# Banded attention: whole operand stacks on chip and scores computed in both orientations, instead of per-tile loads and transposed probabilities

## The edit

Chunks of 512 tokens are stored to DRAM as before, and each is loaded back whole (four DMAs) into `qs` and `ks`, which hold every token: heads 0 to 7 on partitions 0 to 47, heads 8 to 15 on 64 to 111, with two more rows each (MROWS). For every block of 64 tokens scores are computed with queries on partitions, for the row maxima only. The negated maxima are split in two bf16 parts (GpSimd), transposed in 32x32 squares (VectorE), written to DRAM and read back into the two spare rows of `qs` (`maxima_rows`), where rows of ones in `ks` stand against them. Scores are then computed again with keys on partitions, already less the maximum, and ScalarE's exponential writes them as the operand of the product with v. The maxima run six blocks ahead (AHEAD). The band's mask is a matmul of its own into the same PSUM region (`banded`), for both kinds of scores. v is kept whole in `vv` with keys on partitions and zeros and ones set once; the loops are unrolled. In SyncE's order the 24 DMAs of later constants, which stood behind the last tile's load, stand between the last chunk's load and the first `maxima_rows`.

```diff
+def window(b):
+    return [k for k in (b - 1, b, b + 1) if 0 <= k < NBLK and k // BPB == b // BPB]
...
+        stacks = sb("stacks", [P, 8 * TOK])
+        qs = stacks[:, 0:4 * TOK].bitcast(BF16).rearrange("p (j t) -> p j t", j=HPH)
+        ks = stacks[:, 4 * TOK:].bitcast(BF16).rearrange("p (j t) -> p j t", j=HPH)
+        ranking, hidden = stacks[:, 0:3 * TOK], stacks[:, 3 * TOK:6 * TOK]
+        vv = sb("vv", [P, NBLK, 2, 4, PAIR])
...
+            def load(c):
+                sp.wait_ge(stored[c], 16 * (len(Q_ROWS) + len(K_ROWS)))
+                for stack, dst in ((q_stack, qs), (k_stack, ks)):
+                    for r in range(HALF):
+                        sp.dma_start(dst[Q * r:Q * r + ROWS, :, CH * c:CH * (c + 1)],
+                                     stack[D // 2 * r:D // 2 * (r + 1), :, CH * c:CH * (c + 1)].rearrange("(h d) r t -> (d r) h t", h=HPH)).then_inc(stack_in[c], 16)
 
             store(0)
...
+            load(0)
+            for c in range(1, NCH):
+                store(c)
+                load(c)
 
...
+            def maxima_rows(i):
+                b = i % 2
+                sp.wait_ge(mt_ok, i + 1)
+                for k in range(2):
+                    for m in range(2):
+                        at = P * i + Q * k
+                        sp.dma_start(m_stack[:, m, at:at + Q].rearrange("r (e t) -> e r t", e=2), mt[Q * m:Q * (m + 1), b, k, :]).then_inc(max_out[b], 16)
+                sp.wait_ge(max_out[b], 64 * (i // 2 + 1))
+                for r in range(HALF):
+                    sp.dma_start(qs[Q * r + ROWS:Q * r + MROWS, :, P * i:P * (i + 1)],
+                                 m_stack[8 * r:8 * (r + 1), :, P * i:P * (i + 1)].rearrange("(w g) m t -> w (g m) t", w=2)).then_inc(max_in[i % 4], 16)
+            for i in range(NT):
+                maxima_rows(i)
 
...
+            step(nc.gpsimd.memset(vv[:].rearrange("p b c g w -> p (b c g w)"), 0.0))
+            pairs = vv[:].rearrange("p b c g w -> p (b c g) w")
+            for m in range(2):
+                ins = nc.gpsimd.memset(pairs[Q * m:Q * (m + 1), :, VW * m + DH:VW * (m + 1)], 1.0)
+            step(ins)
+            ins = nc.gpsimd.memset(mp[:], 0.0)
+            ins.then_inc(vv_clear, 1)
...
+            def maxima_parts(i):
+                b = i % 2
+                part = mp[:, b].rearrange("p k (r w g) -> p k r w g", r=4, w=2)[:, :, 0:2]
+                pool.wait_ge(neg_ok, 4 * (i + 1))
+                if i >= 2:
+                    pool.wait_ge(mt_ok, i - 1)
+                nc.gpsimd.tensor_copy(part[:, :, :, 0, :], negm[:, b]).then_inc(mp_hi, 1)
+                pool.wait_ge(mp_hi, i + 1)
+                nc.gpsimd.tensor_tensor(part[:, :, :, 1, :], negm[:, b], part[:, :, :, 0, :], ALU.subtract).then_inc(mp_ok, 1)
+            for i in range(NT):
+                maxima_parts(i)
+            pool.wait_ge(on_ok, NT)
+            for z in (delta, bt, ct):
+                ins = nc.gpsimd.memset(z, 0.0)
+            step(ins)
             pool.wait_ge(consts, 16 * N_CONST)
...
+            def probs(b):
+                keys = window(b)
+                cols = slice(Q * (keys[0] - b + 1), Q * (keys[-1] - b + 2))
+                for c in range(2):
+                    u = 2 * b + c
+                    act.wait_ge(sT_done, u + 1)
+                    if c == 0 and b >= 4:
+                        act.wait_ge(pv_done, b - 2)
+                    for r in range(HALF):
+                        got = bank[4 + (2 * u + r) % 3][:, 0:2 * KEYS].rearrange("p (g k) -> p g k", g=2)
+                        nc.scalar.activation(prT[:, b % 4, c, 2 * r:2 * (r + 1), cols], got[:, :, cols], ACT.Exp).then_inc(exp_ok, 1)
...
             for c in range(NCH):
                 act.wait_ge(on_t, c + 1)
...
+                    dve.wait_ge(vv_clear, 1)
+                blocks = CH // Q
+                for m in range(2):
+                    half = slice(Q * m, Q * (m + 1))
+                    V.tensor_tensor(vv[half, blocks * c:blocks * (c + 1)].rearrange("p b c g w -> p b (c g) w")[:, :, :, VW * m:VW * m + DH],
+                                    bank[6 + c % 2][half, :].rearrange("p (b g d) -> p b g d", b=blocks, d=DH),
+                                    bv[half, :].rearrange("p (g d) -> p g d", d=DH).unsqueeze(1).to_broadcast([Q, blocks, 8, DH]), ALU.add).then_inc(v_ok, 1)
...
+            def maxima(b, c):
+                keys, u = window(b), 2 * b + c
+                cols = slice(Q * (keys[0] - b + 1), Q * (keys[-1] - b + 2))
+                if c == 0 and b % 2 == 0 and b >= 4:
+                    dve.wait_ge(mp_ok, b // 2 - 1)
                 dve.wait_ge(s_done, u + 1)
...
+            def maxima_T(i):
+                dve.wait_ge(mp_ok, i + 1)
+                if i >= 2:
+                    dve.wait_ge(max_out[i % 2], 64 * (i // 2))
+                V.transpose(mt[:, i % 2].rearrange("p k g -> p (k g)"), mp[:, i % 2].rearrange("p k g -> p (k g)")).then_inc(mt_ok, 1)
...
+            def out_norm(i):
+                dve.wait_ge(o_back, i + 1)
+                back = bank[7][:, 2 * P:].rearrange("p (n w) -> p n w", w=32)[:, :, 0:PAIR].rearrange("p n (m w) -> p n m w", m=2)
+                V.reciprocal(rden[:], back[:, :, :, DH]).then_inc(rden_ok, 1)
                 dve.wait_ge(rden_ok, i + 1)
...
+                if b % 2 == 0 and b >= 2:
+                    maxima_T(b // 2 - 1)
+            for t in range(NBLK + 3):
+                b = t + AHEAD
+                if b < NBLK:
+                    maxima(b, 0)
+                if b % 2 == 0 and b <= NBLK:
+                    maxima_T(b // 2 - 1)
+                if t >= 4 and t % 2 == 0:
+                    out_norm(t // 2 - 2)
+                if b < NBLK:
+                    maxima(b, 1)
 
             def residual(r, c, src, done):
...
+            def banded(out, b):
+                edges = [s for s in (0, 1) if 0 <= b + 2 * s - 1 < NBLK and (b + 2 * s - 1) // BPB == b // BPB]
+                for r in range(HALF):
+                    for m in range(2):
+                        to = out[r][Q * m:Q * (m + 1), 0:2 * KEYS].rearrange("p (g s k) -> p g s k", g=2, s=3)
+                        if len(edges) == 2:
+                            mm(to[:, :, 0:3:2, :], eye[Q * r:Q * (r + 1), :], band[Q * r:Q * (r + 1)], start=True, stop=False, skip_group_check=True)
+                        else:
+                            s = edges[0]
+                            mm(to[:, :, 2 * s, :], eye[Q * r:Q * (r + 1), :], band[Q * r:Q * (r + 1), :, s, :], start=True, stop=False, skip_group_check=True)
+            def products(out, b, c, fixed, moving, rows):
+                keys = window(b)
+                for p in range(2):
+                    for r in range(HALF):
                         for m in range(2):
...
+                            j, own = 4 * c + 2 * p + m, slice(Q * r, Q * r + rows)
+                            at = KEYS * p + Q * (keys[0] - b + 1)
+                            ins = mm(out[r][Q * m:Q * (m + 1), at:at + Q * len(keys)], fixed[own, j, Q * b:Q * (b + 1)],
+                                     moving[own, j, Q * keys[0]:Q * (keys[-1] + 1)], start=False, stop=True, skip_group_check=True)
+                return ins
+            def scores(b, c):
+                u = 2 * b + c
+                if c == 0 and (b == 0 or (b + 1) % (CH // Q) == 0 and b + 1 < NBLK):
+                    pe.wait_ge(stack_in[(b + 1) // (CH // Q)], 16 * 4)
+                if u >= 2:
+                    pe.wait_ge(neg_ok, u - 1)
+                out = [bank[2 * (u % 2) + r] for r in range(HALF)]
+                banded(out, b)
+                products(out, b, c, qs, ks, ROWS).then_inc(s_done, 1)
+            def scores_T(b, c):
+                u = 2 * b + c
+                if c == 0 and (b == 0 or b % 2 == 1 and b + 1 < NBLK):
+                    i = (b + 1) // 2
+                    pe.wait_ge(max_in[i % 4], 32 * (i // 4 + 1))
+                if u >= 1:
+                    pe.wait_ge(exp_ok, 2 * u - 1)
+                out = [bank[4 + (2 * u + r) % 3] for r in range(HALF)]
+                banded(out, b)
+                products(out, b, c, ks, qs, MROWS).then_inc(sT_done, 1)
+            def times_v(q):
+                keys = window(q)
+                if q % 2 == 0 and q >= 2:
+                    pe.wait_ge(on_ok, q // 2)
+                pe.wait_ge(exp_ok, 4 * (keys[-1] + 1))
+                for c in range(2):
+                    at = P * c + Q * (q % 2)
+                    for k in keys:
+                        s = q - k + 1
+                        for g in range(4):
+                            ins = mm(bank[7][32 * g:32 * g + PAIR, at:at + Q], vv[:, k, c, g, :], prT[:, k % 4, c, g, Q * s:Q * (s + 1)],
+                                     start=k == keys[0], stop=k == keys[-1], skip_group_check=True)
                 ins.then_inc(pv_done, 1)
 
             def out_back(i):
 
                 pe.wait_ge(oT_ok, i + 1)
                 for c in range(2):
```

(137 more changed lines are left out.)

174 lines of the change are left out of this document (46 added, 128 removed).

## What the kernel has to compute

```python
# LN, attention, LN, mixture of experts, LN, state-space layer, LN, mixture of experts; x is [2, 1024, 128]
H, W = 16, 64; DH = 8
q, k, v = (LN(x) @ w_q.T + b_q), (... w_k ...), (... w_v ...)      # each reshaped to (n, t, H, DH)
pos = t_idx + r_idx - W                                           # r_idx in 0..2W: 129 keys around each query
valid = (pos >= 0) & (pos < t_len)
scores = einsum('nthd,ntwhd->nhtw', q, k[:, clip(pos)]) / sqrt(DH)
scores = where(valid, scores, -inf)
p = softmax(scores, axis=-1)
out = einsum('nhtw,ntwhd->nthd', p, v[:, clip(pos)]).reshape(n, t, d) @ w_o.T + b_o
x = x + out
```

## Baseline

| | |
|---|---|
| time, median of 3 runs | 478.08 us (477.88 to 481.75) |
| span of the profiled execution | 474.1 us, 10676 instructions |
| PE (TensorE) | 363.4 us busy (77%), 4182 matmuls |
| DVE (VectorE) | 272.3 us (57%) |
| ACT (ScalarE) | 228.2 us (48%) |
| POOL (GpSimd) | 138.4 us (29%) |
| DMA | 76909 packets, 47.80 MB, of them under 512 B 44314 |
| 110 to 140 us of the span (inside attention) | PE busy 28.96 us, DVE 27.14, ACT 28.13, granted clock 1.00 |
| 170 to 182 us | PE busy 8.37 us, granted clock 0.72 |

### Profiler output for the unedited kernel

The page is one execution under the profiler, slowest core; times in us unless marked ns, Lnnn a source line. Parts: engine busy times, 40 slices in busy tenths (PEclk is TensorE's granted clock), DMA queues, the critical chain, the costliest instruction groups (busy, mean ns, idle before and its releaser), DMA issues.

```text
span 474.1 us, 10676 instructions
## 1 busy us (share of the span) xinstructions
PE 363.4 (77%) x4182; PEld 273.0 (58%) x4182; DVE 272.3 (57%) x692; ACT 228.2 (48%) x558; POOL 138.4 (29%) x239
## 2 busy tenths in 40 slices
PE   0756897799999966968899998058079688999960
PEld 0434665577777656745677777032077466787750
DVE  3485785698989867279916211333872998141112
ACT  2544795799999945421145441075543112344410
POOL 2545120112212142001660455360030025504460
PEclk9995998999999987565999999559655659999995
DMA  7799999998998986000114441500000001144416
GB/s 184 136 217 227 129 229 217 108 100 105 97 117 100 128 268 197 1 0 1 47 46 109 148 139 52 165 28 1 0 1 0 1 7 41 52 116 146 132 55 185
DMA packets 76909, 47.80 MB, mean 101 GB/s; under 512 B 44314, under 2 KB 72506, under 8 KB 76764
## 3 DMA queue, kind: packets, MB, share of 16 engines
q1 hardware_dynamic: 74508, 42.95, 47.3%
q0 software_dynamic: 2368, 4.41, 2.8%
HBM read 34.55 MB, written 16.35 MB: 107 GB/s over the span
## 4 chain that ended last, share of the span: by engine, by line
PE 42%; DVE 28%; DMA 14%; SPq 6%; ACT 4%; issue 3%; POOL 2%; POOLq 0%; DVEq 0%
DMA hidden<-in_padrow 8%; PE psum L1082 7%; PE psum L1062 5%; PE psum L1012 5%; DVE ranking L741 5%; DVE ranking L743 5%; PE psum L904 3%; PE psum L1003 3%; DVE pTa L647 3%; PE psum L868 3%; PE psum L898 3%; DMA k_stack<-parts 2%; SPq L216 2%; DVE st L580 2%; PE psum L1099 2%
## 5 line engine op out<-in xcount | busy, mean ns | idle before, releaser
L463 ACT ACTIVATE pr<-psum,negm 128x192 f32<-128x192 f32 x256 | 87.2, 431 | 8.4 <-DVE negm L624 7.2
L624 DVE TENSOR_REDUCE negm<-psum 128x4 f32<-128x768 f32 x64 | 61.0, 955 | 20.8 <-PE psum L898 20.7
L410 POOL DMA_INDIRECT ex_out<-yg,number x42 | 39.5, 940 | 63.4 <-DVE yg L797 54.2
L405 POOL DMA_INDIRECT ex_in<-xn,slot_i x32 | 33.0, 1032 | 81.6 <-DVE slot_i L760 73.1
L510 ACT ACTIVATE hidden<-psum,b 128x512 f32<-128x512 f32 x32 | 22.0, 688 | 72.1 <-PE psum L1003 72.1
L857 PE MATMUL psum<-ident,xn 128*128 128x128 f32 x64 | 16.3, 405 | 40.1 <-ACT xn L434 28.6
L434 ACT ACTIVATE xn<-x,ln_shift,ln_rstd 128x128 f32<-128x128 f32 x64 | 26.3, 483 | 42.7 <-DVE ln_shift L591 42.5
L647 DVE COPY pTa<-psum 128x512 f32<-128x512 f32 x64 | 43.9, 686 | 5.2 <-PE psum L906 3.2
L527 ACT ACTIVATE hidden<-psum,b 128x320 f32<-128x320 f32 x56 | 29.5, 527 | 34.2 <-PE psum L1062 33.7
L904 PE MATMUL psum<-ident,pr 128*128 128x128 f32 x256 | 42.7, 291 | 3.4 <-DVE pTa L647 2.9
L898 PE MATMUL psum<-hidden,qt 113*64 113x192 bf16 x512 | 35.1, 263 | 13.0 <-DMA hidden<-in_padrow 11.0
(11 more groups left out here) (161 smaller groups left out, 653.0 us busy)
## 6 DMA issues: line engine op xcount, KB each, us to landing
hidden<-k_stack SPq DMA_DIRECT2D x32, 288.0 KB
w<-in_W SPq DMA_DIRECT2D x32, 256.0 KB, 3.1
qt<-q_stack SPq DMA_DIRECT2D x16, 192.0 KB
ex_in<-in_empty SPq DMA_DIRECT2D x2, 1128.8 KB, 9.1
hidden<-ex_out SPq DMA_DIRECT2D x8, 256.0 KB, 4.0
xg<-ex_in SPq DMA_DIRECT2D x28, 64.5 KB, 2.4
hidden<-in_band_k SPq DMA_DIRECT2D x4, 384.0 KB
q_stack<-parts SPq DMA_DIRECT2D x4, 384.0 KB, 5.6
```

What stands on the lines that cost most here:

```text
L405: nc.gpsimd.indirect_dma_start(ex_in[f], bass.IndirectOffsetOnAxis(ap=slot_i[:, t:t + 1], axis=0), xn[:, t, :], None).then_inc(S["scattere ...
L410: nc.gpsimd.indirect_dma_start(ex_out[f], bass.IndirectOffsetOnAxis(ap=number[0:m, e, j:j + 1], axis=0), yg[0:m, e % 2, j, :], None).then_ ...
L463: ins = nc.scalar.activation(pr[:, b, h, KEYS * p:KEYS * (p + 1)], bank[2 * b + h][:, KEYS * p:KEYS * (p + 1)], ACT.Exp, bias=negm[:, b, j ...
L624: V.tensor_reduce(negm[:, b, :].rearrange("p (h g) -> p h g", h=HALF), psum[:, 2 * b:2 * b + 2, 0:2 * KEYS].rearrange("p h (g k) -> p h g ...
```

## On the chip

The edit cost 5.8% of the run time.

The changed kernel takes 505.25 us (median of 4 runs, 503.26 to 508.43), the kernel before beside it 477.98 us: a ratio of 1.0575, with an interval of 1.0525 to 1.0626. It is slower by 27 us. Its profiled execution spans 502.4 us, against 474.1.

A forecast was written before the change was run, and what follows sets the result against it. TensorE was taken to pace mid-attention, with no gain per block, while the later start moves attention's end from 176 to near 197 us; 478 + 21 + 1 (GpSimd's clearing) is 500 us, range 476 to 522.

The forecast's parts named there:

- The start: Start of attention: until about 80 us TensorE has only the first seven blocks' scores, where before it works from 38 us.
- A chunk: SyncE's stores and loads: 6 us of issue and some 6 us of landing, so a chunk every 12.5 us.
- The 24 constants: SyncE's queue after the last load, issued near 69 us: 24 constants take 5 us by estimate.
- The round trip: Behind the constants, the first maxima go through DRAM and back: another 5 us.
- A block of 64 queries: TensorE in attention: about 3.6 us a block after the change against 3.4 before, so no gain.
- the unit of 12 score matmuls: TensorE's score unit, 12 matmuls instead of 8: between 0.47 and 0.67 us, estimated 0.55; four a block, 2.2 us.
- What is left of a block: Transposing the output back and short waits between exponential and PSUM banks: some 0.5 us a block.
- the strongest case for a faster kernel: Four 64x64 quadrants overlap, block 2.9 us, round trip starts at 72: 470 us; faster by over 1% had chance 0.14.
- the last six blocks: End of attention: six blocks without further maxima, at 3.1 us each.
- what follows: From 80 us: 26 blocks at 3.6, six at 3.1 and 5 for the tail, 117 us; attention ends near 197.
- GpSimd's clearing: Clearing of the state-space tiles behind attention: costs 1 us more.

The follow-up runs named there:

- run 84: Not a run number: 84 is us slower; that run is the changed kernel with score matmuls reading one row half only, 588.77 us, ratio 1.2278.

## Looking back

### Why the prediction was right, and which of its steps were not

The forecast was slower, 500 us in a range of 476 to 522; the measured time is 505.25 us against 477.98. The direction and its cause were right, but two large terms were off, in opposite ways.

**The main cause.** The new structure makes TensorE wait for the row maxima to go through DRAM before the first transposed scores, and SyncE issues that round trip only behind all chunks' stores and loads and 24 DMAs of constants. TensorE stood still for 46.3 us, until 99.7 us; the kernel before began its scores at 37.7 us and from then on waited for loads for some 6 us in all. With the round trip left out, and all other work in place, the kernel took 478.08 us beside 478.15 of the one before: the round trip is worth the whole 27 us. With the constants alone moved behind it, the time was 490.69 us, less by 14.6.

**The start was put at 80 us and came at 99.7.** Three terms were too small. A chunk was put at 12.5 us and took 15.8 to 16.0: behind the load of the chunk before, the last DMA of a store landed 8.6 to 9.3 us after SyncE had issued it, where the first store, with no load ahead of it, took 4.8, and where I had taken the 5.6 us of the kernel before. The 24 constants were put at 5 us, an estimate without a row, and took 14.0 (79.37 to 93.41), 0.41 us or more each on SyncE, however small. The round trip was put at 5 us and took 6.2.

**A block of 64 queries was put at 3.6 us and takes 2.8.** The step that failed is the unit of 12 score matmuls, of which a block has four: 0.55 us by my estimate from the matmuls of before, 0.28 measured at full clock. Before, the contraction took 113 rows, and 8 matmuls 0.45 us; now each matmul has at most 64 rows, and those of heads 0 to 7 and of heads 8 to 15, on the two halves of TensorE's rows, run side by side. With all of them on one row half a unit took 1.07 us instead of 0.53 at the same clock of 0.50, so without that overlap a unit would take about 0.53 us at full clock, by estimate, close to what I had put down. With the row halves in turn instead of alternating nothing changed (506.22 us). What is left of a block beside its four units and the product with v, 0.9 us, was put at 0.5. The Trainium skill, TensorEngine Tiling (Array Packing), Key Properties, says that different tiles can execute weight loads and matmuls in parallel; by that rule one row half alone has to take twice as long, and the runs agree (1.07 against 0.53 us). I had this only as the strongest case for a faster kernel, with 2.9 us a block; the block came out there, and the start took it back. One term was also added up wrongly: the last six blocks, which have no maxima to compute, were put at 3.1 us, but without two of the four units of 0.55 they come to 2.5, 3.6 us less in all. That the kernel is slower came for the reason given; that 505 lies so near to 500 is luck: the start was put 19.7 us too short, and what follows 14.6 too long.

**The end.** From the start to the last tile normalised it was 102.4 us (99.7 to 202.1) where 117 was forecast, and 140.3 in the kernel before. The quicker blocks saved more than the 14.6 us; 6.3 went to TensorE's stalls without a releaser near the fills of the expert buffers, 2.9 to two further waits for maxima, and the first 11 us ran at a granted clock of 0.50. GpSimd's clearing was put at 1 us and cost 5: the three clearings (2.71 us) and the addition of the bias (4.51 us) stand in a row after attention, and the first addition to x follows the last tile by 7.8 us instead of 2.7. With the clearing moved behind the addition the kernel took 500.08 us.

**The extra work of TensorE as the cause** (doubled scores, masks) is refuted: with it all in place and no round trip the kernel took 478.08 us, the time of the one before, and with constants and fills held back as well 466.82 us, a ratio of 0.9723. Whether the kernel before would gain from holding them back too, no run tried.

**Where the gain of the cheaper blocks went without the round trip.** I had expected 457 us there and got 478. Attention ended at 167.05 us instead of the expected 152, and 16.7 us in it are TensorE's stalls with no releaser, all beside bulk DMA traffic; the part behind attention was another 4.6 us longer in that profile than in that of the changed kernel, for a reason that is open. With constants and fills held back the two later stalls went from 4.53 to 0.19 us and from 1.43 to nothing, and the granted clock, which had fallen to 0.50 with each, stayed at 1.00; attention ended 5.9 us earlier. That the traffic causes these two is shown; for the three before them, beside the chunks' stores and loads, it is not. That traffic does so by delaying the unrolled loops' instructions, 38 packets on the instruction queue over the changed kernel's span where the looped kernel had 21, is argued from one such packet beside each of the longer stalls, and the quiet stretch has such packets too, without a stall; no run tried it with loops. The median fell by 11 us and the span of the profiled executions by 5.4 (471.9 to 466.5), because the execution profiled with constants and fills in their old place was the fastest of its ten (474.06 us), and the one with them held back the slowest of its four (468.65).

Putting the maxima's round trips between the chunks brought the start to 61.9 us but the time only to 486.16 us: three of the small writes then waited 7 to 8 us behind a chunk's load on the same queue, TensorE waited for maxima for another 12.8 us, and stood still for 6.8 us without a releaser.

### What to carry to other kernels

When a change adds a round trip that everything after it needs, look at what stands ahead of it in the order of its DMA queue, and count each DMA's issue (here 0.4 us and more, however small) and the landing of the bulk in front. A first wait of tens of microseconds shows as an empty stretch on all compute engines beside busy DMA; cheaper steady work, 2.8 instead of 3.4 us a block here, does not show in the time until that stretch is gone. Unrolled loops beside heavy DMA traffic deserve a look at stalls with no releaser.

### What the hardware showed that I had not expected

- Matmuls on the two row halves overlapped whether the halves alternated or came six at a time: 0.28 to 0.30 us for 12 of them either way. That column halves overlap as well, no run here tested.
- TensorE's clock fell before the long wait: the granted clock was 1.00 until 34 us and 0.50 (1.2 GHz) from 36 us on, after TensorE's matmuls had ended at 31.2 us. It stayed at 0.50 while TensorE computed the first maxima (42 to 54 us, 8.93 of 12 us busy), through the wait of 46 us and for 11 us behind it, and was back at 1.00 (2.4 GHz) by 111 us. With the score matmuls on one row half alone it stayed at 0.50 from 100 to 240 us, with TensorE busy for 30.00 of 30 us and then 50.00 of 50. That TensorE was busy throughout did not bring the clock back there; what would have, no run shows. That and the doubled unit together made that run 84 us slower than the changed kernel.
- Stalls of TensorE of 4.53 and 1.43 us were each followed by some microseconds at a granted clock of 0.50; without them the same stretch ran at 1.00.
- A DMA of 0.1 KB took SyncE's queue as long to issue as one of 64 KB, 0.42 and 0.47 us.
